# Input norm of a Mamba and expert kernel: normalize on ScalarE, modulate on VectorE in two instructions over four tiles

## Chip, cores and metric

The kernel runs on one core of one Trainium2 chip. The metric is the device time of one execution in microseconds (us). The engines are named TensorE (PE), VectorE (DVE), ScalarE (ACT), GpSimd (POOL) and SyncE (SP), which only issues DMAs here.

## What is computed

Four batches of 1024 tokens with 256 features each go through a state space block and then through a feed forward block with one expert per batch. The shift, scale and gate vectors of both blocks (`sa, ca, ga, sb, cb, gb`) come from a small matrix product per batch. The part that matters here is the input side of the first block: a layer norm, the modulation by `1 + ca` and `sa`, and a second layer norm.

```python
h = _layernorm(x, axis=-1) * (1 + ca) + sa          # input of the first block
x = x + ga * attn(h)
h = _layernorm(x, axis=-1) * (1 + cb) + sb
x = x + gb * ffn(h)

def attn(x):                                        # the first block
    h = _layer_norm(x, norm_w, norm_b)              # the second norm
    xs, res = split(h @ in_proj_w)
    xs = silu(conv4(xs))
    dr, Bm, Cm = split(xs @ x_proj_w)
    delta = softplus(dr @ dt_proj_w + dt_proj_b)
    y = selective_scan(xs, delta, -exp(A_log), Bm, Cm, D)   # 16 states, 512 channels
    return (y * silu(res)) @ out_proj_w + x
```

## The kernel before

**Sections and positions.** The 4096 tokens are cut into 8 sections of 512 (`TL`), numbered k = 0 to 7, two per batch. A section has 16 slots, one per state `n`, and a slot has 4 positions, one per group of 128 channels, so 64 positions. `SLOTS` is 128. Each engine runs its own program over all slots and positions. At each position VectorE does one scan of 128 x 512 (L938) and up to one step of `y` (L948), ScalarE does one exp for a later scan (L676), TensorE transposes the states (L1140) and GpSimd makes the scan's input `h = du * B` in two products of 128 x 1024 per slot (L558) and multiplies the last 128 tokens by C (`z`, L567). Three buffers of `h` and two PSUM banks `pA` of exp results tie the engines: exp of position q waits until scan q-2 is done, and a product waits until the slot three back has been transposed and multiplied.

**What is placed between.** Everything else is placed by hand at positions. `PRE_POS` gives the position of each step that prepares section k, relative to the start of the loop's section k-1 (a negative one lies in the section ahead of that); `HEAD_POS` does so for k=0, which is done ahead of the loop, and `FIRST_POS` for k=1. `POST_POS` places the steps that finish an earlier batch in pieces of 256 tokens (out projection, second norm, expert), from the third section of the loop on. An engine runs `scan_part`, then the `pre` steps of a position, then its `post` steps (TensorE and GpSimd have `pre` and `post` first). Engines are tied by semaphores alone and each runs its steps strictly in this order.

**The input norms.** `x_t` holds the section's 512 tokens as 4 tiles of 128 tokens on the partitions and 256 features (`JT` = 4, `j` numbers them); for k=1 the tile `x_two` in the memory of `yg_s` does. The steps for section k are, with their table positions for k of 2 and more:

- `ln1`, `ln1b` (-29, -28), VectorE: bn_stats per tile (L922), bn_aggr (L927), mean and variance in `mv_p`.
- `ln1_rs` (-26), GpSimd: variance + eps (L574), power -0.5 (L576) into `rs_p`.
- `ln2a` (-23), VectorE: per tile `hm = (x - mean) * (1 + ca)` (L984, four instructions), the row `pre_row[:, 0:D]` being a second operand from SBUF.
- `ln2b` (-23), VectorE: per tile `hm = hm * rstd + sa` (L990, four instructions).
- `ln2s`, `ln2sb` (-22), VectorE: statistics of `hm`.
- `ln2_rs` (-19), GpSimd: add (L582), negated mean (L583), power (L585), and their product (L587).
- `hn`, `hnb` (-6, -4), ScalarE: the second norm by `activation` with scale and bias per token (L713, two tiles each).
- `hxm`, `hx` (21, 25), GpSimd: the residual, `x_t + hm * ga` (L591, L595).

For k=1 these steps have small positions in the first section of the loop (`ln1_rs` 3, `ln2a` 4, `ln2b` 5), beside the `hxm` and `hx` of k=0 (1 and 3 there). For k=0 they come before the loop; `ln2a` waits there for the modulation row, which VectorE copies from PSUM.

**Around position 38 to 42** (-26 to -22 in the table) ScalarE has, besides one exp per position, of the section ahead: `up0_out` (post, 38, L824), `conv3_out` (40, L757), `up1_out` (post, 40, L824), exp 41, then the four exps of positions 42 to 45 in one go into `hn` and `hnT` (`AHEAD`), the silus of `xs` and `sres` (L768, L771) and `gelu` (L829). TensorE has the convolution (`conv3`, L1226) and the expert's first matmul (`up0`, `up1`, L1297); `up1` at position 38 waits for `up0_out`. At 43 TensorE starts the matmuls with `w_x` (L1244), which need the silu of `xs`. The four scans of positions 42 to 45 read their exps from SBUF.

```python
def exp(i, dt):
    ...
    if S == NSEC - 1 or not 0 <= e < 4:
        wait(act, s_scan, KI * i + dt - 1)
    else:
        act.wait_ge(s_pp, filled(S + 1, "hnT1" if e < 2 else "res3"))
```

Of the kernel before, what the change touches and what calls it, by code (L numbers as in the profile page):

```python
# [12 lines left out]
P = 128  # L13
# [20 lines left out]
    ln1=-29, ln1b=-28, ln1_rs=-26, ln2a=-23, ln2b=-23, ln2s=-22, ln2sb=-22, ln2_rs=-19, hn=-6, hnb=-4, hxm=21, hx=25, move=8,  # L34
# [14 lines left out]
    ln1=0, ln1b=0, ln1_rs=2, ln2a=4, ln2b=4, ln2s=6, ln2sb=6, ln2_rs=8, hn=10, hnb=10, move=9, hxm=64 + 1, hx=64 + 3,  # L49
# [11 lines left out]
FIRST_POS = dict(PRE_POS, ln1=0, ln1b=1, ln1_rs=3, ln2a=4, ln2b=5, ln2s=6, ln2sb=7, ln2_rs=8, hn=9, hnb=10, hxm=11,  # L61
# [59 lines left out]
def build(nc, x, norm_w, norm_b, in_proj_w, conv_w, conv_b, x_proj_w, dt_proj_w, dt_proj_b, A_log, D_param,  # L121
          out_proj_w, Wp1, bp1, Wp2, bp2, W1, b1, W2, b2, Wo, bo, c, wmod, out):
    ctx = ExitStack()
    with ctx:
# [3 lines left out]
        def sem(name):  # L128
# [772 lines left out]
        def _(dve):  # L901
# [70 lines left out]
            def pre(step, k):  # L972
                if step in ("ln1", "ln1b"):
# [459 lines left out]
```

## Time and profile before

| what | value |
|---|---|
| median of 3 runs | 1208.62 us (1204.94 to 1213.3) |
| the profiled execution | 1211.13 us |
| its span, first to last instruction | 1209.3 us |
| mean granted TensorE clock | 0.895 of full speed |
| busy share PE, PEld, DVE, ACT, POOL | 77%, 52%, 86%, 58%, 78% |

The page of the profile gives each engine's busy time, the chain of work that ended last, and groups of instructions by line with the mean of one in ns and the idle time ahead of it. A row of a timeline is: start in us, length in us, engine, line, operation, output<-inputs, count, and in brackets the idle time of the engine before it with what released it. A merged row (x4) runs from the start of its first instruction to the end of its last. An instruction's length in such rows contains the time in which it had begun and could not go on.

### The profile page before, as it was taken

How to read it: one execution, taken by the hardware profiler on the slowest of the kernel's cores; microseconds unless marked ns; L12 is line 12 of the kernel's file. 1: busy time of each engine (PE TensorE's matmuls, PEld its weight loads, DVE VectorE, ACT ScalarE, POOL GpSimd, SP SyncE). 2: the span in 40 equal slices, each digit the busy share in tenths (PEclk: the TensorE clock that was granted, in tenths of full speed). 3: DMA queues.
4: the chain of work that ended last, by engine and by line, in shares of the span. 5: the costliest groups of instructions: out<-in, count | busy, mean ns of one | idle time of the engine just before them, and what ended most of it. 6: DMA issues, size and time to landing. Idle time of an engine off the chain costs nothing.

```text
span 1209.3 us, 13986 instructions
## 1 busy us (share of the span) xinstructions
PE 931.2 (77%) x4280; PEld 625.3 (52%) x4280; DVE 1034.1 (86%) x1306; ACT 703.3 (58%) x1148; POOL 940.6 (78%) x578
## 2 busy tenths in 40 slices
PE   4857874887578786997789696897789696777778
PEld 1334433543454465654665465654565455655666
DVE  2588998999899989998999989999889879999720
ACT  1535575556655676567666577467766476457342
POOL 5078979997999599796989599797989679789200
PEclk8977987898799898998799798998899898889799
DMA  5012210320132402231032402230122412411011
GB/s 147 25 61 90 81 37 30 101 79 24 44 124 73 140 33 70 88 105 46 31 114 92 139 33 70 88 105 24 53 105 70 132 40 70 157 70 35 1 44 35
DMA packets 64827, 87.79 MB, mean 73 GB/s; under 512 B 15722, under 2 KB 52590, under 8 KB 63726
## 3 DMA queue, kind: packets, MB, share of 16 engines
q1 hardware_dynamic: 61570, 86.89, 22.0%
q8 instruction: 35, 0.57, 0.2%
q10 hardware_dynamic: 3184, 0.02, 0.2%
q14 instruction: 38, 0.31, 0.1%
HBM read 70.80 MB, written 16.09 MB: 72 GB/s over the span
## 4 chain that ended last, share of the span: by engine, by line
PE 29%; DVE 18%; POOL 17%; issue 14%; ACT 4%; DVEq 0%; POOLq 0%; ACTq 0%
POOL h L558 8%; DVE h L938 6%; DVE y L948 5%; PE pH L1140 5%; PE pp L1226 4%; PE pq L1310 4%; POOL z L567 3%; PE pq L1297 3%; POOL delta L600 2%; PE pp L1213 2%; PE pp L1244 2%; DVE hm L984 2%; PE pY L1148 2%; PE pA L1297 1%; POOL du L604 1%
## 5 line engine op out<-in xcount | busy, mean ns | idle before, releaser
L558 POOL TENSOR_TENSOR h<-du,b_bc 128x1024 f32<-128x1024 f32 x256 | 604.6, 2375 | 110.1 <-PE pH L1140 68.4
L676 ACT ACTIVATE pA<-delta,A_c 128x512 f32<-128x512 f32 x484 | 332.0, 691 | 259.5 <-DVE h L938 257.9
L1140 PE MATMUL pH<-ident,h 128*128 128x128 f32 x1536 | 257.9, 299 | 112.8 <-DVE y L948 83.4
L938 DVE TENSOR_TENSOR_SCAN h<-pA,carry,h 128x512 f32<-128x512 f32 x244 | 306.8, 1271 | 15.9 <-ACT pA L676 15.7
L938 DVE TENSOR_TENSOR_SCAN h<-pA,h 128x512 f32<-128x512 f32 x240 | 288.0, 1212 | 36.0 <-ACT pA L676 32.0
L948 DVE SCALAR_TENSOR_TENSOR y<-pH,C_t,y 128x512 f32<-128x512 f32 x384 | 280.0, 729 | 24.5 <-PE pH L1140 23.9
L1140 PEld LDWEIGHTS pH<-ident,h 128*128 128x128 f32 x1536 | 197.2, 153 | 194.6 <-DVE y L948 123.6
L567 POOL TENSOR_TENSOR z<-h,c_bc 128x512 f32<-128x512 f32 x128 | 169.3, 1322 | 12.6 <-DVE h L938 12.6
L1213 PE MATMUL pp<-hnT,w_in 128*128 128x512 f32 x248 | 126.2, 607 | 7.2 <-ACT hnT L725 3.7
L1148 PE MATMUL pY<-ident,z 128*128 128x128 f32 x512 | 86.7, 297 | 44.3 <-POOL z L567 44.2
L1226 PE MATMUL pp<-xpre,diag_w 128*128 128x512 f32 x224 | 115.0, 628 | 0.0
L1148 PEld LDWEIGHTS pY<-ident,z 128*128 128x128 f32 x512 | 67.5, 153 | 83.0 <-POOL z L567 58.0
L1244 PE MATMUL pp<-xs,w_x 128*128 128x512 f32 (+1 forms) x120 | 70.3, 729 | 21.6 <-ACT xs L768 21.6
L1297 PE MATMUL pq<-h2T,w 128*128 128x256 f32 x192 | 54.4, 409 | 11.3 <-issue 6.2
L1310 PE MATMUL pq<-g,w 128*128 128x256 f32 x192 | 56.5, 424 | 2.2 <-ACT g L829 2.2
L1226 PEld LDWEIGHTS pp<-xpre,diag_w 128*128 128x128 f32 x224 | 40.0, 203 | 25.0 <-issue 25.0
L1213 PEld LDWEIGHTS pp<-hnT,w_in 128*128 128x128 f32 x248 | 40.7, 194 | 23.1 <-issue 13.1
L1297 PEld LDWEIGHTS pq<-h2T,w 128*128 128x128 f32 x192 | 36.9, 205 | 28.7 <-issue 10.4
L1244 PEld LDWEIGHTS pp<-xs,w_x 128*128 128x128 f32 (+1 forms) x120 | 21.9, 199 | 55.8 <-issue 54.2
L1352 PE MATMUL pq<-w_out,yg_c 128*128 128x256 f32 x176 | 46.2, 391 | 3.7 <-DVE x L1059 3.7
L1310 PEld LDWEIGHTS pq<-g,w 128*128 128x128 f32 x192 | 36.6, 208 | 17.8 <-issue 10.8
L582 POOL TENSOR_TENSOR rs_p<-mv_p,eps_c 128x4 f32<-128x4 f32 x8 | 6.7, 841 | 48.2 <-DVE mv_p L927 48.2
(214 smaller groups left out, 1265.0 us busy)
## 6 DMA issues: line engine op xcount, KB each, us to landing
b_bc<-brow_d SPq DMA_DIRECT2D x64, 512.0 KB, 3.6
c_bc<-crow_d SPq DMA_DIRECT2D x64, 128.0 KB, 4.0
yg_d<-yg_s SPq DMA_DIRECT2D x7, 1024.0 KB, 4.2
yg_c<-yg_d SPq DMA_DIRECT2D x12, 512.0 KB, 5.6
w<-in_L_ffn_W SPq DMA_DIRECT2D x8, 512.0 KB, 4.0
x_t<-in_L_attn_x SPq DMA_DIRECT2D x7, 512.0 KB, 4.4
hx_d<-x_t SPq DMA_DIRECT2D x7, 512.0 KB, 2.9
hx_c<-hx_d SPq DMA_DIRECT2D x12, 256.0 KB, 5.7
```

The source lines that it names most:

```text
L558: gp.tensor_tensor(h[:, i % HB, two, :], du[:, S % 2, two, :], b_bc[:, i // 2 % 2, i % 2:i % 2 + 1, :].to_broadcast((P, 2, TL)), ALU.mult) ...
L567: gp.tensor_tensor(z[:, j % ZB, :, :], h[:, j % HB, :, LA * P:], c_bc[:, j // 2 % 2, j % 2:j % 2 + 1, :].to_broadcast((P, KI, P)), ALU.mul ...
L676: nc.scalar.activation(exp_place(i, dt), delta[:, S % 2, dt, :], ACT.Exp, scale=A_c[:, dt, n:n + 1]).then_inc(s_dA, 1)
L938: nc.vector.tensor_tensor_scan(h[:, i % HB, dt, :], exp_place(i, dt), h[:, i % HB, dt, :], first, ALU.mult, ALU.add).then_inc(s_scan, 1)
L948: nc.vector.scalar_tensor_tensor(y[:, S % 2, lt, :], pH[(NV * j + lt) % 2][:, :], C_t[:, S % 2, lt, n:n + 1], y[:, S % 2, lt, :], ALU.mult ...
L1140: last = nc.tensor.transpose(pH[(NV * j + lt) % 2][:, dt * P:(dt + 1) * P], h[:, j % HB, dt, lt * P:(lt + 1) * P], ident[:, :])
L1148: last = nc.tensor.matmul(pY[:, dt * P:(dt + 1) * P], z[:, j % ZB, dt, :], ident[:, :], start=False, stop=(j % NS == NS - 1), is_transpose ...
L1213: last = nc.tensor.matmul(bank_of(k, name)[:, :], w_in[:, kd, part + kk * P:part + (kk + 1) * P], hnT[:, kd, :], start=(kd == 0), stop=(kd ...
L1226: last = nc.tensor.matmul(bank_of(k, name)[:, :], diag_w[:, kk, tap, :], xpre[:, kk, tap:tap + TL], start=(tap == 0), stop=(tap == KC - 1))
L1244: last = nc.tensor.matmul(bank_of(k, name)[0:rows, :], w_x[:, kk, cols], xs[:, kk, :], start=(kk == 0), stop=(kk == KI - 1))
L1297: last = nc.tensor.matmul(bk(step[:3])[:, (kk % 2) * CH:(kk % 2 + 1) * CH], w_1[:, kd, kk * P:(kk + 1) * P], w.h2T[:, kd, :], start=(kd == ...
L1310: last = nc.tensor.matmul(bk("down")[:, kd * CH:(kd + 1) * CH], w_2[:, kk, kd * P:(kd + 1) * P], w.g[:, kk, :], start=(kk == 0), stop=(kk ...
```

## The change

ScalarE now makes the first norm, `hm = x * rstd - mean * rstd`, per tile with scale and offset per token (new steps `xn` and `xnb`, two tiles each); GpSimd's `ln1_rs` therefore also computes the negated mean and its product with rstd (4 small operations in place of 2) and uses rows 2 and 3 of `rs_p`. VectorE's `ln2a` multiplies `hm` by `1 + ca` in one tensor_tensor over all four tiles, `ln2b` adds `sa` in one more. Three semaphores are new, of which two are used. For k=1 `ln2a` moves from position 4 to 5.

```diff
 PRE_POS = dict(
-    ln1=-29, ln1b=-28, ln1_rs=-26, ln2a=-23, ln2b=-23, ln2s=-22, ...
+    ln1=-29, ln1b=-28, ln1_rs=-26, xn=-26, xnb=-25, ln2a=-23, ln2b=-23, ln2s=-22, ...
 HEAD_POS = dict(
-    ln1=0, ln1b=0, ln1_rs=2, ln2a=4, ln2b=4, ...
+    ln1=0, ln1b=0, ln1_rs=2, xn=3, xnb=3, ln2a=4, ln2b=4, ...
-FIRST_POS = dict(PRE_POS, ln1=0, ln1b=1, ln1_rs=3, ln2a=4, ln2b=5, ln2s=6, ...
+FIRST_POS = dict(PRE_POS, ln1=0, ln1b=1, ln1_rs=3, xn=4, xnb=4, ln2a=5, ln2b=5, ln2s=6, ...
+        s_n1, s_xn, s_hg = sem("s_n1"), sem("s_xn"), sem("s_hg")
 # GpSimd
                 if step == "ln1_rs":
                     wait(gp, s_hn, 2 * k)
+                    wait(gp, s_nrm, 4 * k)
                     gp.wait_ge(s_pst, 2 * k + 1)
                     gp.tensor_tensor(rs_p[:, 0, :], mv_p[:, :, 1], eps_c[:, :], ALU.add).then_inc(s_prs, 1)
-                    gp.wait_ge(s_prs, 2 * k + 1)
+                    gp.tensor_tensor(rs_p[:, 2, :], zero_c[:, :], mv_p[:, :, 0], ALU.subtract).then_inc(s_prs, 1)
+                    gp.wait_ge(s_prs, 4 * k + 1)
                     gp.tensor_tensor(rs_p[:, 1, :], rs_p[:, 0, :], mhalf[:, :], ALU.pow).then_inc(s_prs, 1)
+                    gp.wait_ge(s_prs, 4 * k + 3)
+                    gp.tensor_tensor(rs_p[:, 3, :], rs_p[:, 2, :], rs_p[:, 1, :], ALU.mult).then_inc(s_prs, 1)
                 if step == "ln2_rs":
                     gp.wait_ge(s_pst, 2 * k + 2)
-                    gp.wait_ge(s_prs, 2 * k + 2)
+                    gp.wait_ge(s_prs, 4 * k + 4)
+                    gp.wait_ge(s_xn, 2 * k + 2)
 # ScalarE
+                if step in ("xn", "xnb"):
+                    if step == "xn":
+                        act.wait_ge(s_prs, 4 * k + 4)
+                        wait(act, s_hx, k)
+                    for j in (0, 1) if step == "xn" else (2, 3):
+                        last = nc.scalar.activation(hm[:, j, :], x_of(k)[:, j, :], ACT.Identity, scale=rs_p[:, 1, j:j + 1],
+                                                    bias=rs_p[:, 3, j:j + 1])
+                    last.then_inc(s_xn, 1)
 # VectorE
                 if step == "ln2a":
-                    dve.wait_ge(s_prs, 2 * k + 2)
+                    dve.wait_ge(s_xn, 2 * k + 2)
                     ...
-                    wait(dve, s_hx, k)
-                    for j in range(JT):
-                        last = nc.vector.scalar_tensor_tensor(hm[:, j, :], x_of(k)[:, j, :], mv_p[:, j, 0:1],
-                                                              pre_row[:, 0:D], ALU.subtract, ALU.mult)
-                    last.then_inc(s_pch, 1)
+                    nc.vector.tensor_tensor(hm[:, :, :], hm[:, :, :], pre_row[:, None, 0:D].to_broadcast((P, JT, D)), ALU.mult
+                                            ).then_inc(s_hg, 1)
                 if step == "ln2b":
-                    dve.wait_ge(s_pch, 3 * k + 2)
-                    for j in range(JT):
-                        last = nc.vector.scalar_tensor_tensor(hm[:, j, :], hm[:, j, :], rs_p[:, 1, j:j + 1],
-                                                              pre_row[:, D:2 * D], ALU.mult, ALU.add)
-                    last.then_inc(s_hm, 1)
+                    dve.wait_ge(s_hg, k + 1)
+                    nc.vector.tensor_tensor(hm[:, :, :], hm[:, :, :], pre_row[:, None, D:2 * D].to_broadcast((P, JT, D)),
+                                            ALU.add).then_inc(s_hm, 1)
```

The counts of `s_pch` in the statistics follow (2 per section in place of 3).

## Rows read from the trace of the kernel before

**Rows 1.** The page, parts 1 and 4: busy time of the engines; the chain by line

```profile
PE 931.2 (77%) x4280; PEld 625.3 (52%) x4280; DVE 1034.1 (86%) x1306; ACT 703.3 (58%) x1148; POOL 940.6 (78%) x578
...
POOL h L558 8%; DVE h L938 6%; DVE y L948 5%; PE pH L1140 5%; PE pp L1226 4%; PE pq L1310 4%; POOL z L567 3%; PE pq L1297 3%; POOL delta L600 2%; PE pp L1213 2%; PE pp L1244 2%; DVE hm L984 2%; PE pY L1148 2%; PE pA L1297 1%; POOL du L604 1
```

**Rows 2.** The groups by line and shape: out<-in, shapes, count | busy us, mean ns | idle

```profile
L676 ACT ACTIVATE pA<-delta,A_c 128x512 f32<-128x512 f32 x484 | 332.0, 691 | 259.5 <-DVE h L938 257.9
...
L984 DVE SCALAR_TENSOR_TENSOR hm<-x_t,mv_p,pre_row 128x256 f32<-128x256 f32 x28 | 31.4, 1178 | 0.0
```

**Rows 3.** Timeline of VectorE, norm of section 3: start us, us, what [idle before <-releaser]

```profile
274.32 1.27 DVE L938 TENSOR_TENSOR_SCAN h<-pA,carry,h 128x512 f32<-128x512 f32 x1
...
279.16 4.79 DVE L984 SCALAR_TENSOR_TENSOR hm<-x_t,mv_p,pre_row 128x256 f32<-128x256 f32 x4
283.99 1.67 DVE L990 SCALAR_TENSOR_TENSOR hm<-hm,rs_p,pre_row 128x256 f32<-128x256 f32 x4
```

**Rows 4.** Timeline of GpSimd in the same stretch

```profile
270.90 0.20 POOL L574 TENSOR_TENSOR rs_p<-mv_p,eps_c 128x4 f32<-128x4 f32 x1 [0.89 <-DVE mv_p L927]
...
272.18 4.67 POOL L558 TENSOR_TENSOR h<-du,b_bc 128x1024 f32<-128x1024 f32 x2
...
278.04 4.84 POOL L558 TENSOR_TENSOR h<-du,b_bc 128x1024 f32<-128x1024 f32 x2
```

**Rows 5.** Timeline of VectorE, norm of section 2, a stretch with one instruction

```profile
154.88 2.57 DVE L984 SCALAR_TENSOR_TENSOR hm<-x_t,mv_p,pre_row 128x256 f32<-128x256 f32 x1
```

**Rows 6.** Timelines of VectorE and of GpSimd before the first scan

```profile
60.80 1.22 DVE L1020 TENSOR_TENSOR delta<-delta,du 128x1024 f32<-128x1024 f32 x1
62.05 3.26 DVE L1026 TENSOR_TENSOR du<-delta,xs 128x1024 f32<-128x1024 f32 x1
...
61.39 2.84 POOL L558 TENSOR_TENSOR h<-du,b_bc 128x1024 f32<-128x1024 f32 x1 [30.99 <-DMA b_bc<-brow_d]
```

**Rows 7.** Timeline of GpSimd, norm of section 1

```profile
76.93 0.20 POOL L574 TENSOR_TENSOR rs_p<-mv_p,eps_c 128x4 f32<-128x4 f32 x1
...
81.93 2.52 POOL L558 TENSOR_TENSOR h<-du,b_bc 128x1024 f32<-128x1024 f32 x1
93.83 0.20 POOL L582 TENSOR_TENSOR rs_p<-mv_p,eps_c 128x4 f32<-128x4 f32 x1 [9.39 <-DVE mv_p L927]
...
95.22 0.20 POOL L587 TENSOR_TENSOR rs_p<-rs_p 128x4 f32<-128x4 f32 x1
```

**Rows 8.** Timeline of ScalarE, the same stretch

```profile
95.45 1.09 ACT L713 ACTIVATE hn<-hm,rs_p 128x256 f32<-128x256 f32 x2 [2.58 <-POOL rs_p L587]
```

**Rows 9.** Timelines of GpSimd, ScalarE and TensorE, norm of section 4

```profile
402.36 0.20 POOL L574 TENSOR_TENSOR rs_p<-mv_p,eps_c 128x4 f32<-128x4 f32 x1 [1.64 <-DVE mv_p L927]
...
407.73 2.36 POOL L558 TENSOR_TENSOR h<-du,b_bc 128x1024 f32<-128x1024 f32 x1 [1.73 <-issue]
...
404.17 0.84 ACT L824 ACTIVATE g<-pq,b_c 128x256 f32<-128x256 f32 x2 [2.19 <-PE pq L1297]
...
406.13 1.03 PE L1297 MATMUL pq<-h2T,w 128*128 128x256 f32 x4
```

**Rows 10.** Timelines of GpSimd, ScalarE, TensorE and VectorE, norm of section 5

```profile
537.32 0.23 POOL L574 TENSOR_TENSOR rs_p<-mv_p,eps_c 128x4 f32<-128x4 f32 x1
...
536.69 0.84 ACT L824 ACTIVATE g<-pq,b_c 128x256 f32<-128x256 f32 x2 [0.55 <-PE pq L1297]
...
538.64 1.03 PE L1297 MATMUL pq<-h2T,w 128*128 128x256 f32 x4
...
556.91 0.66 PE L1140 MATMUL pH<-ident,h 128*128 128x128 f32 x4 [1.91 <-DVE h L938]
...
545.17 5.25 DVE L984 SCALAR_TENSOR_TENSOR hm<-x_t,mv_p,pre_row 128x256 f32<-128x256 f32 x4
```

**Rows 11.** Timeline of VectorE, norm of section 1

```profile
78.28 6.84 DVE L984 SCALAR_TENSOR_TENSOR hm<-yg_s,mv_p,pre_row 128x256 f32<-128x256 f32 x4 [5.68 <-POOL rs_p L576]
...
86.82 1.66 DVE L990 SCALAR_TENSOR_TENSOR hm<-hm,rs_p,pre_row 128x256 f32<-128x256 f32 x4
```

More of the change, by code:

```diff
@@ L33 @@
 PRE_POS = dict(
-    ln1=-29, ln1b=-28, ln1_rs=-26, ln2a=-23, ln2b=-23, ln2s=-22, ln2sb=-22, ln2_rs=-19, hn=-6, hnb=-4, hxm=21, hx=25, move=8,
+    ln1=-29, ln1b=-28, ln1_rs=-26, xn=-26, xnb=-25, ln2a=-23, ln2b=-23, ln2s=-22, ln2sb=-22, ln2_rs=-19, hn=-6, hnb=-4, hxm=21, hx=25, move=8,
     hnT0=10, hnT0_out=11, hnT1=11, hnT1_out=12,
@@ L48 @@
 HEAD_POS = dict(
-    ln1=0, ln1b=0, ln1_rs=2, ln2a=4, ln2b=4, ln2s=6, ln2sb=6, ln2_rs=8, hn=10, hnb=10, move=9, hxm=64 + 1, hx=64 + 3,
+    ln1=0, ln1b=0, ln1_rs=2, xn=3, xnb=3, ln2a=4, ln2b=4, ln2s=6, ln2sb=6, ln2_rs=8, hn=10, hnb=10, move=9, hxm=64 + 1, hx=64 + 3,
     hnT0=14, hnT0_out=15, hnT1=16, hnT1_out=17,
@@ L60 @@
 )
-FIRST_POS = dict(PRE_POS, ln1=0, ln1b=1, ln1_rs=3, ln2a=4, ln2b=5, ln2s=6, ln2sb=7, ln2_rs=8, hn=9, hnb=10, hxm=11,
+FIRST_POS = dict(PRE_POS, ln1=0, ln1b=1, ln1_rs=3, xn=4, xnb=4, ln2a=5, ln2b=5, ln2s=6, ln2sb=7, ln2_rs=8, hn=9, hnb=10, hxm=11,
                  hx=13)
@@ L976, in pre @@
                         wait(dve, s_nrm, 4 * k)
-                    stats(x_of(k), st_p, mv_p, s_pch, 3 * k + 1, s_pst, step == "ln1b")
+                    stats(x_of(k), st_p, mv_p, s_pch, 2 * k + 1, s_pst, step == "ln1b")
                 if step == "ln2a":
-                    dve.wait_ge(s_prs, 2 * k + 2)
+                    dve.wait_ge(s_xn, 2 * k + 2)
                     if k % 2 == 0 and k > 0:
                         dve.wait_ge(s_prow, 16 * (k // 2 + 1))
-                    wait(dve, s_hx, k)
-                    for j in range(JT):
-                        last = nc.vector.scalar_tensor_tensor(hm[:, j, :], x_of(k)[:, j, :], mv_p[:, j, 0:1],
-                                                              pre_row[:, 0:D], ALU.subtract, ALU.mult)
-                    last.then_inc(s_pch, 1)
-                if step == "ln2b":
-                    dve.wait_ge(s_pch, 3 * k + 2)
-                    for j in range(JT):
-                        last = nc.vector.scalar_tensor_tensor(hm[:, j, :], hm[:, j, :], rs_p[:, 1, j:j + 1],
-                                                              pre_row[:, D:2 * D], ALU.mult, ALU.add)
-                    last.then_inc(s_hm, 1)
+                    nc.vector.tensor_tensor(hm[:, :, :], hm[:, :, :], pre_row[:, None, 0:D].to_broadcast((P, JT, D)), ALU.mult
+                                            ).then_inc(s_hg, 1)
+                if step == "ln2b":
+                    dve.wait_ge(s_hg, k + 1)
+                    nc.vector.tensor_tensor(hm[:, :, :], hm[:, :, :], pre_row[:, None, D:2 * D].to_broadcast((P, JT, D)),
+                                            ALU.add).then_inc(s_hm, 1)
                 if step in ("ln2s", "ln2sb"):
                     dve.wait_ge(s_hm, k + 1)
-                    stats(hm, st_p, mv_p, s_pch, 3 * k + 3, s_pst, step == "ln2sb")
+                    stats(hm, st_p, mv_p, s_pch, 2 * k + 2, s_pst, step == "ln2sb")
                 if step in ("vconv2", "vconv3"):
```

## The prediction

> **What bounds the kernel now.** I read the page first. VectorE is busy 86% of the span, more than any other engine, and the chain that ended last holds the first modulation row, hm L984, with 2% of the span [rows 1]. The groups by line say why so cheap an operation costs so much: the 28 instructions of L984 that read x_t average 1178 ns, although the same shape at L990 runs four of them in 1.67 us [rows 2, 3]. The timelines of single stretches show the reason. In section 3 (k=3) the four instructions of L984 take 4.79 us and the four of L990 1.67 us [rows 3], while GpSimd runs two products of 4.84 us together from 278.04 [rows 4]. One by one (k=2), the second of the four takes 2.57 us, which is the length of one product [rows 5]. So an instruction of VectorE that reads two operands from SBUF waits until a running GpSimd product is over, and the next one waits for the next product; the two last are free, because GpSimd has then gone idle in front of ln2_rs, which needs the statistics of this very result (in k=1 it waits 9.39 us there [rows 7]). The reverse shows too: a product that starts at 61.39 under the VectorE addition of 60.80 to 62.02 ends at 64.23, 2.21 after it, and the VectorE product of 62.05 ends at 65.31, 1.08 after that [rows 6]. An undisturbed VectorE tensor_tensor over 128x1024 takes 1.22 us [rows 6].
>
> **The change part by part.** It acts once in each of k=0 to 7.
>
> *VectorE.* Eight instructions (2 x 1.67 = 3.34 us without waiting) become two of 1.22 = 2.44 us. Only 0.9 us is certain, as waiting remains. With A the product that VectorE meets and B the next, the first tensor_tensor ends 1.08 us after A, B ends 2.21 later (held up meanwhile), and the second tensor_tensor ends 1.08 after B: A's end + 4.37 us. The new pair thus waits for two products as the eight did.
>
> *GpSimd.* ln1_rs took from 270.90 to 272.18, 1.28 us [rows 4]. Of the new chain ln2_rs is a copy: from its first instruction to the start of its last is 95.22 - 93.83 = 1.39 us, and that last takes 0.20 [rows 7]; the next product starts some 1.55 after the first, so + 0.27 us for what is behind it (products, then z). Nothing needs it sooner, but where GpSimd has no gap, A ends 0.27 later.
>
> *ScalarE.* Two activations take 1.09 us and started 0.23 us after the last GpSimd operation did [rows 8], so xn begins 1.62 us after ln1_rs does. Behind xn, on ScalarE, stand up0_out (bias copy for a finished batch, only in k=4 to 7), exp 39, then xnb, exp 40, conv3_out, up1_out, exp 41; for them wait the scans and TensorE. In k=3: xn 272.52 to 273.61; exp 39 (0.69 us [rows 2]) ends about 274.2, and scan 39 started at 274.32 [rows 3]. Hidden, by 0.1 us; xnb and exp 40 end at 275.8, and scan 40 starts only after scan 39 and its y step. If the cover went, each us would be one of VectorE. The bound of the ScalarE work is 0 from below and 2 x 1.09 us per section from above; I take what each stretch gives. Here the Trainium skill has a rule that speaks against the change ("ScalarE: Activation LUTs", section Rules for kernel authors): plain adds and multiplies belong on VectorE. By it the four activations would count fully, 8 x 2.18 = 17 us against 8 x 0.9 gained; by the rows they stand in ScalarE's idle time, so the sum leaves them out.
>
> *k=2 and 3.* A of k=3 starts at 278.04 + 0.27 and ends at 280.67 (product alone 2.36); the pair ends at 285.04, against 283.99 + 1.67 = 285.66: gain 0.62. k=2 gives the same, 0.6.
>
> *k=4 and 6.* GpSimd has a gap of 1.73 us behind ln1_rs [rows 9], which swallows the 0.27: gain 0.9 each. ln1_rs starts at 402.36 [rows 9], xn runs 403.98 to 405.07, and up0_out moves from 404.17 (end 405.01) to about 405.85, while TensorE's next up matmul, which needs it, starts at 406.13 [rows 9]: hidden with 0.3 us to spare. In k=6 up0_out comes later still and is not touched.
>
> *k=5 and 7.* Here GpSimd reaches ln1_rs only at 537.32, without waiting, so xn runs 538.94 to 540.03; up0_out moves from 536.69 to 540.0 and ends at 540.85, and TensorE's up matmul, which ran at 538.64, waits 2.2 us [rows 10]. Behind it on TensorE are conv3c, up1b, and then conv3_out, up1_out and exp 41 on ScalarE: scan 41 and everything on VectorE comes 2.2 us late, at 547.4 in place of 545.17 for ln2. By then A is over and B is not yet started, as it needs TensorE's transpose of the same stretch (its buffer), which is late too. So the first tensor_tensor runs at once (to 548.6), B to 550.8, the second to 551.9; before it was 545.17 + 5.25 + 1.70 = 552.12 [rows 10]. The lock time that is saved pays the stall: 0.2 gained. The silu and the w_x matmuls behind exp 41 are 2.2 late, and the transposes behind the w_x matmuls had 1.91 us of slack [rows 10], so I put these two at -0.2 each (bounds +0.4 and -2.2).
>
> *k=1.* Before, VectorE idled 5.68 us for ln1_rs, then 6.84 us in L984; its L990 ended at 88.48 [rows 11]. Now ln2a is one position later, behind scan 5. ln1_rs starts at 76.93, as two residual operations are ahead of it [rows 7]; all four activations stand at position 4, ahead of exp 5: 78.55 to about 80.65, exp 5 to 81.3, scan 5 and its y step to 83.2. A product there (81.93 + 2.52 = 84.45 [rows 7], about the same now) holds the first tensor_tensor, which ends at 85.53, and GpSimd is idle after it: the second ends at 86.8. Gain 1.6 (bounds 0 and 3).
>
> *k=0.* xn runs beside the wait for the modulation row. The two groups save 2 x 0.45, but now each instruction can hold up GpSimd's diagonals ahead of ln2_rs for up to its own 1.22: bounds +0.9 and -0.9, I take 0.
>
> Sum: 1.6 + 2 x 0.6 + 2 x 0.9 - 2 x 0.2 = **4.2 us**. The profiled execution took 1211.1 us (span 1209.3), so 1206.9 for it; the median shown is 1208.6, 2.5 under it, and from that I forecast **1204.4 us**.
>
> **The rivals.** *The second tensor_tensor slips in ahead of B.* Only a semaphore is between the two. For it: the second L984 instruction began without a gap. Against: it then took 2.57 us, so the product that was already waiting went first [rows 5]. It would save B's 2.2 us in k=2, 3, 4, 6: 8.8 more, 1195.6. The Trainium skill ("SBUF — State Buffer", Who interferes with whom) has issue order decide, and the loser blocked for the whole instruction; the rows agree as far as they go.
>
> *ScalarE's wait for the statistics becomes the bound (slower).* Place: ScalarE at position 38, xn ahead of exp 39 and up0_out. Price: 2.2 us of stall in k=4 to 7, with the lock wait unchanged. It decides where ln1_rs starts over 0.3 us later than 402.36 in k=4, as TensorE has no more slack there. If the lock gives nothing back in k=5 and 7: 4 x (2.2 - 0.6) - 1.2 for k=2 and 3, and nothing in k=1: + 5.2, that is 1213.8. For it: the slack of 0.1 and 0.3 us; against: three of six sections have GpSimd idle before ln1_rs with time in hand.
>
> *The gain is absorbed.* VectorE comes earlier to the end of the stretch, but TensorE's w_x work (started by the silu, which is not sooner) or GpSimd's backlog sets the pace. Only k=1 and some tenths are left: 1207.5. For it: GpSimd products stand behind ln2 in the chain, 8% [rows 1]; against: they start from the statistics, which come sooner.
>
> **How the numbers follow.** Forecast 0.55, absorbed 0.22, slower 0.12, slipping in 0.11. The range: k=5 and 7 at -2.2 instead of -0.2 and k=1 at 0 give 1210.0; the runs before spread 4.7 above and 3.7 below their median, so I add 2: 1212. Below, k=1 at 3, the head at +0.9, k=5 and 7 at +0.4 give 1200.9, less spread and part of the slipping case: 1197. About 1% (12 us) is what a measurement here can tell from no change: faster by more needs slipping in plus luck, 0.10; slower by more needs the second rival in full and more, 0.05; within, 0.85.
>
> **What would show it.** Right: hm tensor_tensor instructions of 2.3 to 2.8 us first and 3.3 second in k=2, 3, 4, 6; no scan late at position 39 or 40 in k=2, 3; TensorE idle about 2 us before its up matmul in k=5 and 7; k=1 with exp 5 behind the activations and ln2 over near 86.8. Wrong: second instructions of 1.22 (slipping in), or ScalarE idle at position 38 by over 2 us in k=4 and 6. The whole is wrong if VectorE's busy time does not fall, or if it falls by the sum and the end does not move.

## The result and the profile after

The changed kernel takes 1206.87 us in the median of 20 runs (1202.54 to 1212.12), the kernel before 1210.32 us in the median of 20 runs, among them the three of the table above. The ratio is 0.9972, with a 95% interval of 0.9958 to 0.9985: 3.4 us less, where 4.2 were forecast. As a time the forecast was 1204.4 us, 2.5 under what was measured; 1.7 of that is that the median of the kernel before was 1208.62 in the three runs and is 1210.32 in the twenty, the other 0.8 is the smaller gain. Of the 20 runs 8 lie at 1202.5 to 1204.2 us, with a mean granted TensorE clock of 0.899 to 0.902, 7 at 1210.3 to 1212.1 with 0.888 to 0.892, and 5 between. The same program, timed again on another occasion, gave 1211.2, against 1210.27 for the kernel before beside it: no gain. So a median of the total is good to some 4 us here, which is the size of the whole forecast gain, and the total alone does not show that the change gains anything. The steps are therefore read in stretches, whose length repeats.

The page of the changed kernel, part 1, the execution with a span of 1204.4 us:

```profile
PE 928.2 (77%) x4280; PEld 624.1 (52%) x4280; DVE 1019.5 (85%) x1258; ACT 718.2 (60%) x1180; POOL 947.5 (79%) x594
```

VectorE's busy time falls by 14.6 us against [rows 1], the span by 4.9. The groups by line and shape of VectorE say where the rest went. Of the kernel before:

```profile
L938 DVE TENSOR_TENSOR_SCAN h<-pA,carry,h 128x512 f32<-128x512 f32 x244 | 306.8, 1271 | 15.9 <-ACT pA L676 15.7
L938 DVE TENSOR_TENSOR_SCAN h<-pA,h 128x512 f32<-128x512 f32 x240 | 288.0, 1212 | 36.0 <-ACT pA L676 32.0 <-POOL h L558 4.0
...
L990 DVE SCALAR_TENSOR_TENSOR hm<-hm,rs_p,pre_row 128x256 f32<-128x256 f32 x32 | 13.5, 484 | 0.2
...
L984 DVE SCALAR_TENSOR_TENSOR hm<-yg_s,mv_p,pre_row 128x256 f32<-128x256 f32 x4 | 6.8, 1767 | 5.7 <-POOL rs_p L576 5.7
```

Of the changed kernel:

```profile
L953 DVE TENSOR_TENSOR_SCAN h<-pA,carry,h 128x512 f32<-128x512 f32 x244 | 306.7, 1271 | 21.0 <-ACT pA L683 20.9
L953 DVE TENSOR_TENSOR_SCAN h<-pA,h 128x512 f32<-128x512 f32 x240 | 288.2, 1212 | 45.8 <-ACT pA L683 40.3 <-POOL h L559 5.0 <-issue 0.2
...
L1001 DVE TENSOR_TENSOR hm<-hm,pre_row 128x1024 f32<-128x1024 f32 x8 | 22.1, 2761 | 0.3
...
L997 DVE TENSOR_TENSOR hm<-hm,pre_row 128x1024 f32<-128x1024 f32 x8 | 17.6, 2200 | 0.0
```

With the 31.4 us of L984 in [rows 2] the rows on `hm` cost 51.7 us before and 39.7 after, 12.0 less. But the scans wait 61.2 us for ScalarE's `pA` in place of 47.7, 13.5 more. Most of that is in three sections: 8.34 us at scan 5 of k=1, in place of the 5.7 us that ln2 waited for GpSimd there, and 1.23 + 1.10 in k=5 (rows below) and 1.27 + 1.10 in k=7.

**k=3, as forecast.** Timelines of the changed kernel, VectorE and GpSimd:

```profile
274.32 1.27 DVE L953 TENSOR_TENSOR_SCAN h<-pA,carry,h 128x512 f32<-128x512 f32 x1
...
279.17 2.63 DVE L997 TENSOR_TENSOR hm<-hm,pre_row 128x1024 f32<-128x1024 f32 x1
281.83 3.27 DVE L1001 TENSOR_TENSOR hm<-hm,pre_row 128x1024 f32<-128x1024 f32 x1
```

```profile
278.36 5.65 POOL L559 TENSOR_TENSOR h<-du,b_bc 128x1024 f32<-128x1024 f32 x2
```

Scan 39 starts at 274.32 in both kernels, so xn was hidden. The products start at 278.36, 0.32 later than in [rows 4] (0.27 were forecast), each tensor_tensor waits for one, and the pair ends at 285.10 (forecast 285.04) against 285.66 in [rows 3].

**k=1.** VectorE and ScalarE of the changed kernel:

```profile
80.97 1.22 DVE L953 TENSOR_TENSOR_SCAN h<-pA,h 128x512 f32<-128x512 f32 x1 [8.34 <-ACT pA L683]
...
82.75 2.42 DVE L997 TENSOR_TENSOR hm<-hm,pre_row 128x1024 f32<-128x1024 f32 x1
85.20 1.23 DVE L1001 TENSOR_TENSOR hm<-hm,pre_row 128x1024 f32<-128x1024 f32 x1
```

```profile
78.28 2.07 ACT L718 ACTIVATE hm<-yg_s,rs_p 128x256 f32<-128x256 f32 x4 [6.28 <-POOL rs_p L582]
```

Exp 5 stands behind the four activations, the first row is held by one product, the second by none: over at 86.43, where 86.8 was forecast and [rows 11] has 88.48.

**k=5.** VectorE, GpSimd, ScalarE and TensorE of the changed kernel:

```profile
539.21 1.28 DVE L953 TENSOR_TENSOR_SCAN h<-pA,carry,h 128x512 f32<-128x512 f32 x1 [1.23 <-ACT pA L683]
...
543.43 1.28 DVE L953 TENSOR_TENSOR_SCAN h<-pA,carry,h 128x512 f32<-128x512 f32 x1 [1.10 <-ACT pA L683]
...
545.27 2.07 DVE L997 TENSOR_TENSOR hm<-hm,pre_row 128x1024 f32<-128x1024 f32 x1
547.38 3.26 DVE L1001 TENSOR_TENSOR hm<-hm,pre_row 128x1024 f32<-128x1024 f32 x1
```

```profile
540.35 2.37 POOL L559 TENSOR_TENSOR h<-du,b_bc 128x1024 f32<-128x1024 f32 x1 [1.31 <-issue]
...
543.89 2.37 POOL L559 TENSOR_TENSOR h<-du,b_bc 128x1024 f32<-128x1024 f32 x1
```

```profile
536.78 1.09 ACT L718 ACTIVATE hm<-x_t,rs_p 128x256 f32<-128x256 f32 x2 [2.78 <-POOL rs_p L582]
537.78 0.81 ACT L839 ACTIVATE g<-pq,b_c 128x256 f32<-128x256 f32 x2
```

```profile
538.65 1.13 PE L1307 MATMUL pq<-h2T,w 128*128 128x256 f32 x4 [1.97 <-ACT g L839]
```

TensorE's stall is there, 1.97 us. But product A runs from 543.89 to 546.26, so it is not over when ln2 comes at 545.27, and the first tensor_tensor takes 2.07 us, not 1.22.

### The profile page after: what moved, and what is told of

The parts are those of the page before. It is cut to its first block and busy times, and to the rows that moved or that the text cites. A ratio compares the mean times of both kernels' runs of the same rounds, so it can differ in the third digit from the quotient of the medians.

```text
span 1204.4 us, 13996 instructions
## 1 busy us (share of the span) xinstructions
PE 928.2 (77%) x4280; PEld 624.1 (52%) x4280; DVE 1019.5 (85%) x1258; ACT 718.2 (60%) x1180; POOL 947.5 (79%) x594
## 5 line engine op out<-in xcount | busy, mean ns | idle before, releaser
L1223 PE MATMUL pp<-hnT,w_in 128*128 128x512 f32 x248 | 130.2, 624 | 12.9 <-ACT sres L758 5.9
L1236 PE MATMUL pp<-xpre,diag_w 128*128 128x512 f32 x224 | 112.2, 614 | 0.0
L751 ACT COPY xpre<-pp 128x512 f32<-128x512 f32 x30 | 17.6, 587 | 40.9 <-PE pp L1223 40.7
```

Source lines behind the costliest of these rows:

```text
L1223: last = nc.tensor.matmul(bank_of(k, name)[:, :], w_in[:, kd, part + kk * P:part + (kk + 1) * P], hnT[:, kd, :], start=(kd == 0), stop=(kd ...
L1236: last = nc.tensor.matmul(bank_of(k, name)[:, :], diag_w[:, kk, tap, :], xpre[:, kk, tap:tap + TL], start=(tap == 0), stop=(tap == KC - 1))
```

## The experiments

Stretches are compared by the starts of the scans at positions 35 and 46 of the section ahead (-29 and -18 in the table): from ahead of ln1 to the first scan that reads its exp from PSUM behind ln2. For k=1 it is from scan 2 to scan 9. Each is a difference of two starts in the timeline of VectorE.

| stretch, us | before | after | after again | activations late | eight tiles | position only | norm by VectorE | no rows |
|---|---|---|---|---|---|---|---|---|
| k=1 | 25.59 | 23.51 | 23.81 | 23.80 | 23.92 | 23.94 | 24.24 | 19.92 |
| k=2 | 27.67 | 27.08 | 27.07 | 27.08 | 27.61 | 27.65 | 28.39 | 26.28 |
| k=3 | 28.03 | 27.46 | 27.45 | 27.44 | 27.97 | 28.02 | 28.74 | 24.96 |
| k=4 | 29.45 | 29.40 | 29.34 | 28.76 | 30.18 | 30.11 | 30.87 | 26.96 |
| k=5 | 28.77 | 29.43 | 29.45 | 28.13 | 29.95 | 28.75 | 29.36 | 27.49 |
| k=6 | 30.48 | 28.60 | 28.58 | 28.67 | 30.11 | 30.61 | 31.02 | 27.40 |
| k=7 | 28.76 | 29.48 | 29.43 | 28.14 | 29.93 | 28.70 | 29.37 | 27.39 |

**The same kernel again.** No edit.

> The changed kernel once more, unaltered. Theory A (the norm stretches decide): each norm stretch is the same to 0.1 us as in the first profile of it (pair of tensor_tensors in section 2 about 6.1 us, section 3 about 5.9, section 5 with TensorE idle 2.0 us ahead of its up matmul), and the ratio to the kernel before is 0.996 to 0.998. Theory B (phase of TensorE's granted clock decides): the stretches at half clock lie elsewhere than in the first profile, the time differs by several us between executions of this same kernel, and the start of a given scan in section 1, position 16, moves by up to 2 us against the first profile while the norm stretches keep their lengths.

1211.2 us in 12 runs, ratio 0.9997 (0.9981 to 1.0012), outside the 0.996 to 0.998 that theory A expected; the profiled one has a span of 1201.2. The stretches repeat within 0.1 us (k=1 within 0.3), as theory A had it, while single runs of this kernel lie up to 10 us apart. The two profiled executions show where their 3.2 us lie:

| us | before | after | after again |
|---|---|---|---|
| start of the first scan | 65.2 | 65.2 | 64.4 |
| from there to the start of the last scan | 1069.9 | 1063.0 | 1062.7 |
| from there to the end | 74.2 | 76.1 | 74.1 |

Little of it lies between the scans, against theory B: 0.8 us are in the head and 2.0 behind the last scan. Right behind that scan TensorE had a granted clock of 0.71 in the first profile, 0.81 in the second and 0.81 in the kernel before. Windows of TensorE (start:end, length, busy with count, granted clock, DMA share, GB/s) up to the same instruction of VectorE, first and second profile:

```profile
1128.30:1141.40 13.10, 11.06 (x51) 0.71 0.00 0
```

```profile
1127.10:1139.20 12.10, 9.73 (x52) 0.81 0.00 0
```

The table shows one thing more. From the first scan to the last the changed kernel is 6.9 us shorter (7.2 in the repetition), but the seven stretches hold only 3.8 (3.6) of it. The other 3.1 come from places where the two programs do the same: mainly, 2.2 are lost behind the stretch of k=2 (last section), 1.5 are gained behind that of k=3, and 3.9 behind that of k=7. Why the last two are gained is not shown.

**The activations behind exp 39: the stall of k=5 and 7.**

```diff
-ln1_rs=-26, xn=-26, xnb=-25,
+ln1_rs=-26, xn=-25, xnb=-25,
```

> xn and xnb both one position later (39) for sections 2 to 7, so behind exp 39 and up0_out. Theory A: TensorE's idle time of 1.97 us ahead of its up matmul in sections 5 and 7 goes; scan 41 there comes 2 us sooner, of which the product that VectorE then meets takes back 1 us; sections 2 and 3 are as in the changed kernel. Together 1 to 3 us under the changed kernel, ratio to before 0.994 to 0.997. Rival: the four activations in one go (2.07 us) hold exp 40 and conv3_out in every section, and the time is the changed kernel's or up to 2 us above it.

1202.38 us, ratio 0.9935 (0.9922 to 0.9948). VectorE of this kernel in k=5, then TensorE:

```profile
543.38 2.79 DVE L997 TENSOR_TENSOR hm<-hm,pre_row 128x1024 f32<-128x1024 f32 x1
546.20 3.27 DVE L1001 TENSOR_TENSOR hm<-hm,pre_row 128x1024 f32<-128x1024 f32 x1
```

```profile
536.63 1.03 PE L1307 MATMUL pq<-h2T,w 128*128 128x256 f32 x4
```

The up matmul waits for nothing, and k=5 and 7 are 1.3 us shorter than in the changed kernel, 0.6 shorter than before. So ScalarE's order cost 1.3 in each of them, 2.6 together, and nothing in k=2 and 3. The 0.6 by which k=4 is shorter here is not the order's doing: the version further down that has the same late activations takes 29.35 us there, like the changed kernel. From the first scan to the last this kernel takes 1061.2 us, 1.8 less than the first profile of the changed one and 1.5 less than the second. The medians differ by more, by 4.5 (8.8 against the repetition), and no trace shows where the rest lies; these are 5 runs, all at 1201.4 to 1205.4.

**The rows in eight instructions over one tile each: what merging is worth.**

```diff
-nc.vector.tensor_tensor(hm[:, :, :], hm[:, :, :], pre_row[:, None, 0:D].to_broadcast((P, JT, D)), ALU.mult
-                        ).then_inc(s_hg, 1)
+for j in range(JT):
+    last = nc.vector.tensor_tensor(hm[:, j, :], hm[:, j, :], pre_row[:, 0:D], ALU.mult)
+last.then_inc(s_hg, 1)
```

and the same for the second row.

> The changed kernel with each of VectorE's two rows as four tensor_tensors of 128x256 in place of one of 128x1024. ScalarE's part alone is left of the change. Theory A (lock wait for two products either way): the first two instructions wait for products A and B, the other six run free at about 0.42 us, so that ln2b ends 0.9 to 1.0 us later than in the changed kernel in each of sections 2 to 7 (6 us together, ratio to before 1.000 to 1.004). Rival (merging is worth nothing, only the instruction count over all): ln2b ends 0.2 to 0.4 later per section and the time is within 2 us of the changed kernel.

1208.61 us, ratio 0.9991 (0.9973 to 1.001). VectorE and GpSimd of this kernel, k=3:

```profile
276.12 4.98 DVE L998 TENSOR_TENSOR hm<-hm,pre_row 128x256 f32<-128x256 f32 x4
281.13 1.43 DVE L1003 TENSOR_TENSOR hm<-hm,pre_row 128x256 f32<-128x256 f32 x4
```

```profile
275.30 4.84 POOL L559 TENSOR_TENSOR h<-du,b_bc 128x1024 f32<-128x1024 f32 x2
```

The stretches of k=2, 3, 5 and 7 grow by 0.5 us, about half of what was expected (k=4 and 6 by 0.8 and 1.5, but these two also differ by 0.7 to 1.2 between kernels that are equal there, see the part on the prediction). The reason is in the second fence: a short VectorE instruction keeps GpSimd from its second product only briefly, so the two products take 4.84 us in all, against 5.65 when a tensor_tensor of 1.22 stands between them. The second product ends at 280.14 and the rows at 282.56, 2.42 later; in the changed kernel it is 285.10 - 284.01 = 1.09. Merging leaves 1.33 us less behind the last product and makes that product end 0.81 later: 0.52.

**The position of k=1 alone,** in the kernel before.

```diff
-FIRST_POS = dict(PRE_POS, ln1=0, ln1b=1, ln1_rs=3, ln2a=4, ln2b=5,
+FIRST_POS = dict(PRE_POS, ln1=0, ln1b=1, ln1_rs=3, ln2a=5, ln2b=5,
```

> The kernel before with one edit: ln2a of section 1 at position 5 instead of 4. Theory A says the gain of 2 us in section 1 came from the whole there, and that the position alone gives a part: scan 5 runs at once at 72.6 instead of behind ln2a, ln2a still waits for the power until 78.28 and for two products, so ln2b ends at about 87 in place of 88.48: 1 to 1.5 us gained, ratio to before 0.999. Rival: the position alone gives all of the 2 us (ratio 0.998), and the new operations in section 1 give nothing.

1210.29 us, ratio 0.9985 (0.9968 to 1.0002), no difference that can be told in the total. The stretch of k=1 falls by 1.65 us, to 23.94; the whole change makes it 23.51. So some four fifths of what k=1 gains is the move of `ln2a` by one position (of the 1.8 in the repetition, nine tenths), somewhat more than the 1 to 1.5 us expected.

**The norm by VectorE, the merged rows kept: what ScalarE's part is worth.** `xn` and `xnb` go; ahead of the first row stands

```diff
+for j in range(JT):
+    last = nc.vector.tensor_scalar(hm[:, j, :], x_of(k)[:, j, :], rs_p[:, 1, j:j + 1],
+                                   rs_p[:, 3, j:j + 1], ALU.mult, ALU.add)
+last.then_inc(s_xn, 2)
```

> The changed kernel with its ScalarE part undone and its merged rows kept: the first norm (times rstd, plus offset) is four instructions of VectorE on 128x256 with two scalars per token, directly ahead of the two tensor_tensors; ScalarE has nothing of it, GpSimd's four small operations stay. Theory (VectorE's time ahead of a running GpSimd product costs nothing, because the first tensor_tensor cannot end before the product does): in k=2, 3, 4 and 6 the four instructions take 1.2 to 1.6 us in all, the first tensor_tensor shrinks by as much (2.6 to about 1.3), and the norm stretch keeps its length within 0.4 us. In k=5 and 7 TensorE's wait for up0_out is gone, so these stretches fall by about 1.3 as in the run with the activations one position later. In k=1 the stretch grows by up to 1. Total between 1203 and 1207, ratio 0.994 to 0.998. So ScalarE's part of the change would be worth nothing outside k=1. Rival (every instruction of VectorE counts in full, so ScalarE's part is what pays): the stretches grow by 1.2 to 1.6 us each, total 8 to 11 us above the changed kernel's, 1214 to 1217, ratio 1.003 to 1.006.

1213.45 us, ratio 1.0014 (1.0 to 1.0027). The theory fell, and the total stays under the 1214 to 1217 of the rival too. The timelines of this kernel, VectorE and GpSimd, k=3:

```profile
277.85 4.69 DVE L989 TENSOR_SCALAR hm<-x_t,rs_p 128x256 f32<-128x256 f32 x4
282.58 1.22 DVE L995 TENSOR_TENSOR hm<-hm,pre_row 128x1024 f32<-128x1024 f32 x1
283.83 1.22 DVE L999 TENSOR_TENSOR hm<-hm,pre_row 128x1024 f32<-128x1024 f32 x1
```

```profile
277.03 4.71 POOL L559 TENSOR_TENSOR h<-du,b_bc 128x1024 f32<-128x1024 f32 x2
```

I had taken it that only an instruction with two operands from SBUF waits for a product. These tensor_scalars read one tensor from SBUF and scalars, and they wait all the same: 4.69 us for four whose shortest takes 0.40. They wait for both products, as the four of L984 did, and both rows then run free, in 1.22 us each. The locks (the two waits for a product) are always the same; what counts is what remains behind the second. Here that is two tensor_scalars and both rows, 285.05 - 281.74 = 3.31 us, against 1.09 in the changed kernel, whose second product ends 0.94 later, counted from the start of the two (5.65 against 4.71): 3.31 - 1.09 - 0.94 = 1.28. And indeed the stretches are 1.3 longer in k=2 and 3, as the rival had it (1.5 in k=4 and 2.4 in k=6, but these two also differ by 0.7 to 1.2 between kernels that are equal there); in k=5 and 7 the stall is gone and they come out level (29.36 against 29.43). So in k=2 and 3 taking the norm off VectorE is worth more (1.3) than merging the rows (0.5). The Trainium skill has the rule that I missed ("SBUF — State Buffer", Who interferes with whom): `tensor_scalar` can enter a mode with two ports and then contends with GpSimd although it reads only one tensor. This trace agrees, by the group of these instructions (ns, least, median and most):

```profile
L989 DVE TENSOR_SCALAR hm<-x_t,rs_p x28: 401/419/2449, 15.8 to 830.8; 128x256 f32<-128x256 f32 x28
```

**One operand in place of two.** Left out: both modulation rows; four bn_stats over 128x512 of `hm` stand in their place.

```diff
-nc.vector.tensor_tensor(hm[:, :, :], hm[:, :, :], pre_row[:, None, 0:D].to_broadcast((P, JT, D)), ALU.mult
+for j in range(2):
+    last = nc.vector.bn_stats(st_p[:, j, :], hm[:, 2 * j:2 * j + 2, :].rearrange("p a c -> p (a c)"))
```

> The changed kernel in which VectorE's two tensor_tensors are replaced by four bn_stats over 128x512, which read one operand from SBUF and take about 2.5 us together; the modulation rows are left out of the result. Theory A (two SBUF operands wait for GpSimd's products): the four run without any wait, the stretch from ln2a to the end of ln2b falls from 6.1, 5.9 and 5.4 us to 2.5 in sections 2 to 7, GpSimd's product B is not held (2.36 in place of 3.3), and 15 to 20 us are gained on the changed kernel, ratio to before 0.980 to 0.986. Rival (the wait is for something else, the buffer hm or ScalarE): they take 5 us or more too.

1200.47 us, ratio 0.9923 (0.9896 to 0.995). VectorE, then GpSimd, k=3:

```profile
272.20 1.27 DVE L998 BATCH_NORM_STATS2 st_p<-hm 128x6 f32<-128x512 f32 x2
273.51 1.29 DVE L1003 BATCH_NORM_STATS2 st_p<-hm 128x6 f32<-128x512 f32 x2
274.71 2.42 DVE L953 TENSOR_TENSOR_SCAN h<-hn,carry,h 128x512 f32<-128x512 f32 x1
```

```profile
271.37 4.68 POOL L559 TENSOR_TENSOR h<-du,b_bc 128x1024 f32<-128x1024 f32 x2
```

Work of the same length runs under the products unhindered, 2.6 us in place of 5.9. That alone does not show that the wait is the second operand's, as bn_stats is another operation and writes little, and the tensor_scalars above wait with one tensor. The next scan shows it better: it reads its exp from SBUF (`hn`) and takes 2.42 us in place of 1.27, and it ends at 277.13, 1.08 us after the product, as the second tensor_tensor of the changed kernel does (1.09). The same instruction with its exp in PSUM is never held: the 484 scans that read `pA` take at most 1.28 us in this trace. So the scan has inherited a wait. Of the 15 to 20 us expected, 6.4 came against the first median of the changed kernel and 10.7 against the repetition.

**No rows.** Left out: both modulation rows, nothing in their place.

```diff
-nc.vector.tensor_tensor(hm[:, :, :], hm[:, :, :], pre_row[:, None, 0:D].to_broadcast((P, JT, D)), ALU.mult
-                        ).then_inc(s_hg, 1)
+pass
```

> The changed kernel without VectorE's two rows (the modulation of the input is left out). Theory A: 5.3 to 6.1 us less in each of sections 2 to 7, 3.6 in section 1, about 2 at the head: 35 to 40 us under the changed kernel if all of it reaches the end, ratio to before 0.965 to 0.97. Rival (the gain is absorbed by TensorE and GpSimd): under 25 us. With the run with one-operand instructions the difference is VectorE's own 2.5 us a section, some 18 us.

1196.65 us, ratio 0.9886 (0.9865 to 0.9908). The rows occupy VectorE for 39.7 us, and leaving them out gains 10.2 against the median first measured of the changed kernel, 14.6 against the repetition, where 35 to 40 were expected. The seven stretches together are 14.6 us shorter. VectorE of this kernel, k=4:

```profile
410.85 0.75 DVE L963 SCALAR_TENSOR_TENSOR y<-pH,C_t,y 128x512 f32<-128x512 f32 x1 [1.99 <-PE pH L1146]
...
414.18 0.75 DVE L963 SCALAR_TENSOR_TENSOR y<-pH,C_t,y 128x512 f32<-128x512 f32 x1 [1.45 <-PE pH L1146]
```

and TensorE:

```profile
404.48 5.46 PE L1250 MATMUL pp<-xs,w_x 128*128 128x512 f32 x8 [3.32 <-ACT xs L783]
```

TensorE's w_x matmuls start only when the silu is there, and the transposes that `y` needs stand behind them. That is the rival "the gain is absorbed". It limits a large gain. The small ones of the change are not taken back: from the end of the stretch of k=3 on, the changed kernel takes no longer than the kernel before on the way to the next stretch (102.0, 104.7, 111.2 and 105.0 us against 103.6, 104.7, 111.5 and 105.0).

**Half of the w_x matmuls, without and with the rows.** Left out: in both the w_x matmuls of k=1 to 7 for 256 of the 512 tokens; in the first also the modulation rows.

```diff
-last = nc.tensor.matmul(bank_of(k, name)[0:rows, :], w_x[:, kk, cols], xs[:, kk, :],
+half = TL // 2 if k > 0 else TL
+last = nc.tensor.matmul(bank_of(k, name)[0:rows, 0:half], w_x[:, kk, cols], xs[:, kk, 0:half],
```

> The kernel without the modulation rows, and in addition the w_x matmuls of k=1 to 7 over 256 of the 512 tokens (the other half of their output stays what it was). Left out: modulation, and half of x_proj. It is to be read against the kernel with the halved matmuls alone. Theory (what a section gains in the norm stretch beyond some tenths is given back because the scans behind it wait for TensorE, which runs the w_x matmuls behind the silu): with half of these matmuls the difference between with and without rows, 10.2 us in the runs with all matmuls, grows by 2 us or more in each of 7 sections, to 20 to 28 us, so about 16 to 20 us below the kernel with the halved matmuls; the waits of y for pH at positions 43 to 45 go. Rival (what is given back is lost elsewhere, to GpSimd's backlog of products): the difference stays at 9 to 13 us.

> The changed kernel with the w_x matmuls of k=1 to 7 over 256 of the 512 tokens, rows and norms as they are. Left out: half of x_proj. It is the partner of the run without rows and with the same halved matmuls. Theory (with the rows in place VectorE reaches these positions just as TensorE is ready): the scans at positions 44 to 48 wait little already, so halving the matmuls gains at most 1 us per section, total 1199 to 1206. Rival (TensorE bounds this stretch by itself, also with the rows): 2 to 3 us per section, total 1184 to 1193.

1172.11 us without the rows (ratio 0.9689, 0.967 to 0.9708) and 1199.31 with them (0.9916, 0.9896 to 0.9936). Leaving out the rows now gains 27.2 us in place of 10.2 (or 14.6, against the 1211.2 of the repetition), at the top of the 20 to 28 expected, and the seven stretches are 23.5 us shorter in place of 14.6. Halving the matmuls alone gains 7.6 against 1206.87. VectorE of the first, k=4, where the waits were 1.99 and 1.45:

```profile
404.17 0.75 DVE L963 SCALAR_TENSOR_TENSOR y<-pH,C_t,y 128x512 f32<-128x512 f32 x1 [0.20 <-PE pH L1146]
406.25 1.22 DVE L953 TENSOR_TENSOR_SCAN h<-pA,h 128x512 f32<-128x512 f32 x1 [1.32 <-ACT pA L683]
```

This shows the absorber: TensorE behind the silu took 13 to 17 us of what leaving out the rows would give. It is not all of it, as some 8 to 13 us are still missing to the 35 to 40; where they went is not shown.

**Further versions.** In the first, all activations also stand behind exp 5 in k=1; in the second, GpSimd adds the second row as well, for k of 2 and more.

```diff
-FIRST_POS = dict(PRE_POS, ln1=0, ln1b=1, ln1_rs=3, xn=4, xnb=4, ln2a=5, ln2b=5,
+FIRST_POS = dict(PRE_POS, ln1=0, ln1b=1, ln1_rs=3, xn=5, xnb=5, ln2a=5, ln2b=5,
```

> The kernel with xn and xnb at position 39, and besides xn and xnb of section 1 at position 5 (behind exp 5) instead of 4. Theory A: exp 5 and scan 5 run at about 72.6 instead of 81, ln2a starts when xn is done, about 79.5 to 80.4, ln2 of section 1 is over 0.8 to 1.5 us sooner, and the time is 0.5 to 1.5 us under the kernel with the later xn, ratio to before 0.992 to 0.994. Rival: GpSimd's products decide there and nothing is gained.

```diff
+if step == "ln2b" and k > 1:
+    gp.wait_ge(s_hg, k + 1)
+    gp.wait_ge(s_prow, 16 * (k // 2 + 1))
+    gp.tensor_tensor(hm[:, :, :], hm[:, :, :], pre_row[:, None, D:2 * D].to_broadcast((P, JT, D)),
+                     ALU.add).then_inc(s_hm, 1)
```

> As the last, and besides the second row (the addition) of sections 2 to 7 by GpSimd, ahead of its z at position 41, where it later idles 4.7 us before ln2_rs. Theory A: VectorE loses its second tensor_tensor (3.27 us); the four scans behind it read two operands from SBUF and now wait for GpSimd's addition or products in its place, which gives back 1 to 2 us; 1 to 2 us a section gained, 6 to 12 in all, ratio to before 0.984 to 0.989. Rival: the waits of the scans of positions 42 to 45 give back all of it, and later products come late: no gain, or up to 5 us slower than the kernel with the later xn.

1201.6 us (0.9925, 0.9909 to 0.9941) and 1200.87 us (0.9918, 0.9901 to 0.9935). Both beat the kernel before and the changed one, and neither can be told from the version with late activations (1202.38). The stretch of k=1 is 20.92 in the first, 2.9 less than in that version, where 0.8 to 1.5 were expected, but the total has only 0.8 of it. The 6 to 12 us expected of the second did not come; its rival, no gain, held. In it, VectorE of k=3 shows where the taken-off row went:

```profile
279.64 1.40 DVE L942 BATCH_NORM_STATS2 st_p<-hm 128x6 f32<-128x256 f32 x4 [1.55 <-POOL hm L586]
...
284.78 3.85 DVE L958 TENSOR_TENSOR_SCAN h<-hnT,carry,h 128x512 f32<-128x512 f32 x2
```

The statistics wait for GpSimd, and the products that it then runs hold the scans that read SBUF.

## Why the prediction was right, and where not

The forecast was a gain of 4.2 us, the measured one is 3.4 (0.15 to 0.42% of 1210.32, that is 1.8 to 5.1). That these two are so close is in part luck: the repetition has no gain in the total, and from scan to scan the profiled executions gain 6.9, of which 3.1 lie where the change does nothing. What can be held against the forecast is each term, from the table of stretches:

- **k=2 and 3** (0.6 each): 0.59 and 0.57. The order of locks, the 0.27 for ln1_rs and the hidden activations were all as stated, to 0.06 us at the pair's end.
- **k=4 and 6** (0.9 each): 0.05 and 1.88, together 1.93 in place of 1.8. The sum comes out, the single terms do not. VectorE, k=6, of the kernel before:

```profile
680.04 0.75 DVE L948 SCALAR_TENSOR_TENSOR y<-pH,C_t,y 128x512 f32<-128x512 f32 x1 [0.28 <-PE pH L1140]
681.06 1.22 DVE L938 TENSOR_TENSOR_SCAN h<-pA,h 128x512 f32<-128x512 f32 x1 [0.26 <-ACT pA L676]
```

  In the changed kernel waits of 0.28 for `pH` and 0.27 for `pA` stand in k=4, and none for `pH` in k=6: TensorE's pace there also differs between kernels that are equal in these sections: k=4 takes 29.45 us before and 30.11 with the position of k=1 changed; with late activations k=4 and 6 take 28.76 and 28.67, and with those of k=1 later too 29.35 and 29.90. The agreement of the sum is therefore luck. In k=4 the activations were hidden as forecast: TensorE's next up matmul of the changed kernel starts without a wait at 404.89, 1.1 us after up0_out, which it needs, has ended.
- **k=1** (1.6): 2.08 measured, 1.8 in the repetition. The second tensor_tensor ran free as forecast; I had all four activations 0.3 us too late. By the experiment on the position, 1.65 of it is the move alone.
- **k=5 and 7** (-0.2 each): -0.66 and -0.72. This is the step that failed. The stall of 2.2 us came (1.97 on TensorE, 2.33 at the scans), but "By then A is over and B is not yet started" was half wrong. Counted from the start of ln1_rs (537.32 in [rows 10], 535.15 here), ln2 came after 10.12 us, as forecast (10.08), but A ended after 11.11 (546.26), where the forecast had 9.8. A itself was 1.3 us later than forecast: the product at 540.35, two ahead of it, had first idled 1.31 us, while in the kernel before

```profile
538.62 4.68 POOL L558 TENSOR_TENSOR h<-du,b_bc 128x1024 f32<-128x1024 f32 x2
```

  the same product followed the one ahead of it without a gap. I had made VectorE 2.2 us late and left GpSimd's chain where it was, though it waits for the same scans and transposes. The version with late activations turns -0.7 into +0.6 in each: of the stall of 2.2 the lock gave back 0.9, not 2.
- **Sum of the stretches**: 2.08 + 0.59 + 0.57 + 0.05 - 0.66 + 1.88 - 0.72 = 3.8 us, in place of 4.2.

The rivals: *slipping in* did not happen; of the eight second tensor_tensors the median takes 3.26 us. *ScalarE's wait* did become the bound in k=5 and 7, but not at the price of 2.2 each; in k=4 and 6 it did not. The 17 us that the activations would have cost if they counted in full did not come either: in k=2 and 3 the norm on ScalarE is 1.3 us cheaper than on VectorE. *Absorbed* forecast 1207.5, nearer to the measured 1206.87 than 1204.4 is, but only because the median of the kernel before rose; its gain was 1.1 us, and the totals of the two occasions can't tell 1.1 from 4.2. The stretches can: k=2 and 3 gained 0.6 each, and behind k=3 nothing of it was given back. Absorption did not decide this change, whose gains are small; without the rows it does, as the pair of runs with halved matmuls shows.

That a tensor_scalar is held too, and a scan on two SBUF operands, was not in the prediction. It cost nothing here, as the changed kernel has no such tensor_scalar and its held scans are as long as before (3.31 us at most in both), but the rule of the forecast, "an instruction of VectorE that reads two operands from SBUF", was too narrow.

## What to carry to other kernels

Where short VectorE instructions meet long GpSimd products, count the locks (the places where one engine's instruction is held until the other's is over) and then what is left behind the last one. In these runs work ahead of the last lock was partly free and work behind it cost in full, and when the held instructions were taken away, the next that could be held took a wait. When a stall moves an engine, move its partners that are tied to the same scans as well before saying which of them is over. An instruction that waits on an in-order engine goes behind what others need: one position later gave 1.3 us in each of two sections, where the change itself gains 0.6 in each of k=2 and 3.

## What the runs showed of the hardware

The lead that VectorE gains in a norm stretch can be lost later at a place where TensorE's granted clock is low. Windows of TensorE (start:end, length, busy with count, granted clock, DMA share, GB/s), behind the norm of k=2; the kernel before:

```profile
218.00:221.60 3.60, 3.37 (x16) 0.53 0.00 0
221.60:231.30 9.70, 6.77 (x43) 1.00 0.53 176
```

The changed kernel, the same windows:

```profile
218.00:221.60 3.60, 0.89 (x9) 0.95 0.00 0
221.60:231.30 9.70, 8.28 (x26) 0.50 0.52 178
```

Both kernels have a stretch at half clock (1.2 in place of 2.4 GHz). In the kernel before it lies in the first window and ends there; in the changed one TensorE's next matmuls came behind 3.17 us of idle time:

```profile
222.06 1.09 PE L1213 MATMUL pp<-ident,hn 128*128 128x128 f32 x4 [3.17 <-issue]
225.82 2.05 PE L1223 MATMUL pp<-hnT,w_in 128*128 128x512 f32 x2 [0.96 <-ACT hnT L740]
```

The pair took 2.05 us, where the kernel before has 1.10 at 227.11, and VectorE paid:

```profile
229.61 0.75 DVE L963 SCALAR_TENSOR_TENSOR y<-pH,C_t,y 128x512 f32<-128x512 f32 x1 [1.61 <-PE pH L1150]
```

It had been 2.2 us ahead of the kernel before and came out level (scans at 232.57 and 232.56). The repetition loses its lead at the same place, with a granted clock of 0.54 in the second window, so this is not what sets its two profiles apart. The clusters of the total, 1203 at a mean clock of 0.90 and 1211 at 0.89, would fit several such places falling one way or the other; only the profiled executions have a trace, and none of this kernel took 1211, so that link is not shown.
